# A gated FFN's down product split into three products of rounded terms and rests

## What was changed

`down` takes rounded terms and rests of both its operands and forms three products for each pair (`three`), where it made one plain float32 product. ScalarE writes the rounded terms by copies into float32r tiles (`hidden_high` for the masked values, `down_high` for the weights), VectorE the rests by subtractions (`hidden_low`, `down_low`). The tiles take SBUF of others: `HSH` and `HSL` lie where the transposes `PT0` and `PT1` come later, so the first use of those waits for the last `down`; `wdH` takes the place of the fourth `hb` and of the first attention's gains, so `hb` has three buffers, freed by the rests and not by `down`. The order of steps in the lists of all engines, and of the loads and the spills, is another; the number of the TensorE's `keep_busy` steps stays.

```diff
-                     [("P0", [P, 4, 2, 4, 32], F32), ("P1", [P, 4, S], F32),
-                      ("PT0", [P, 2, 4, 2, 4, 32], F32), ("PT1", [P, 2, 4, 2, 4, 32], F32)])
+                     [("HSH", [P, 8, S], F32R), ("HSL", [P, 8, S], F32R)],
+                     [("PT0", [P, 2, 4, 2, 4, 32], F32), ("PT1", [P, 2, 4, 2, 4, 32], F32),
+                      ("P0", [P, 4, 2, 4, 32], F32), ("P1", [P, 4, S], F32)])
...
-                      ("keep", [P, 4, S], BF16), ("hb2", [P, 4, S], F32), ("hb3", [P, 4, S], F32),
+                      ("keep", [P, 4, S], BF16), ("hb2", [P, 4, S], F32), ("wdA", [P, 4, D], F32R),
...
         r8 = overlay([("wd", [P, 8, D], F32)],
+                     [("wdL", [P, 8, D], F32R)],
                      [("dnT", [P, 6, D], F32)])
         r6 = overlay([("simn0", [P, TT, S], F32), ("gamma", [P, S], F32), ("beta", [P, S], F32), ("outS", [P, S], F32R)],
+                     [("wdB", [P, 4, D], F32R)],
...
-                if w == 2:
+                if w == 0:
                     sp.wait_ge(ffn_D, NB)
...
             def silu(u, c):
 
                 act.wait_ge(ffn_G, 2 * u + c + 1)
-                if u >= 4 and c == 0:
-                    act.wait_ge(ffn_D, u // 2 - 1)
+                if u >= 3 and c == 0:
+                    act.wait_ge(hs_lo, u - 2)
...
+            def down_high(c):
+                if c == 0:
+                    act.wait_ge(ld_wd, 16)
+                    act.wait_ge(w_lo, 8)
+                else:
+                    act.wait_ge(x_done, NB)
+                act.activation(wdH[c][:], wd[:, 4 * c:4 * c + 4, :], ACT.Copy).then_inc(wd_hi, 1)
+
+            def hidden_high(u):
+
+                act.wait_ge(ffn_hs, u + 1)
+                act.wait_ge(*((ffn_D, u // 2) if u >= 2 else (x_done, NB)))
+                act.activation(HSH[:, 4 * (u % 2):4 * (u % 2) + 4, :], hb[u % 3][:], ACT.Copy).then_inc(hs_hi, 1)
...
+            def hidden_low(u):
+                dve.wait_ge(hs_hi, u + 1)
+                k = slice(4 * (u % 2), 4 * (u % 2) + 4)
+                dve.tensor_tensor(HSL[:, k, :], hb[u % 3][:], f32(HSH[:, k, :]), ALU.subtract).then_inc(hs_lo, 1)
+
+            def down_low(c):
+                dve.wait_ge(wd_hi, c + 1)
+                dve.tensor_tensor(wdL[:, 4 * c:4 * c + 4, :], wd[:, 4 * c:4 * c + 4, :], f32(wdH[c][:]), ALU.subtract).then_inc(wd_lo, 1)
...
             def pt_low(w):
+                if w == 0:
+                    dve.wait_ge(ffn_D, NB)
...
             def groups():
                 dve.wait_ge(ld_idx, 32)
+                dve.wait_ge(ffn_D, NB)
...
             def down(b, it):
                 if it == 0:
-                    pe.wait_ge(ffn_hs, 2 * b + 2)
+                    pe.wait_ge(hs_lo, 2 * b + 2)
                     if b == 0:
-                        pe.wait_ge(ld_wd, 16)
+                        pe.wait_ge(wd_lo, 2)
                     else:
                         pe.wait_ge(x_done, 4 + b)
-                for j in range(8):
-                    last = pe.matmul(bank[:, 6, it * D:(it + 1) * D], hb[(2 * b + j // 4) % 4][:, j % 4, it * P:(it + 1) * P],
-                                     wd[:, j, :], start=(j == 0), stop=(j == 7))
+                rows = slice(it * P, (it + 1) * P)
+                last = three(bank[:, 6, it * D:(it + 1) * D], [(HSH[:, j, rows], HSL[:, j, rows], wdH[j // 4][:, j % 4, :], wdL[:, j, :])
+                                                               for j in range(8)])
...
             product(2, 0)
-            fold_low("M3")
-            groups()
-            compare(1)
+            hidden_low(0)
             product(2, 1)
-            ln_low(6)
-            select(1)
-            ln_start(7)
+            down_low(0)
+            down_low(1)
             apply(1)
+            product(3, 0)
+            fold_low("M4")
+            hidden_low(1)
```

More of the change, by code:

```diff
@@ L175, in two_layers @@
         cosT, sinT, kNrot, cosN, sinN = (r5[k] for k in ("cosT", "sinT", "kNrot", "cosN", "sinN"))
-        hb = [r4[f"hb{i}"] for i in range(4)]
+        hb = [r4[f"hb{i}"] for i in range(3)]
+        wdH, wdL = [r4["wdA"], r6["wdB"]], r8["wdL"]
         ab, near, g2, g3, far, keep = (r4[k] for k in ("ab", "near", "g2", "g3", "far", "keep"))
@@ L226, in two_layers @@
         dummy_set = sem("dummy_set")
+        wd_hi, wd_lo, hs_hi, hs_lo = (sem(k) for k in ("wd_hi", "wd_lo", "hs_hi", "hs_lo"))
         dn_hi, dn_lo, at_lo = sem("dn_hi"), sem("dn_lo"), sem("at_lo")
@@ L311, in _ @@
             key_load()
+            x_load(1)
             ident_load()
-            x_load(1)
             x_load(2)
+            w_load(0)
             kr_load(0)
+            qr_load(0)
+            kcq_load(0)
             gain_load()
-            w_load(0)
-            qr_load(0)
+            qr_load(1)
             x_load(3)
-            kcq_load(0)
+            qr_load(2)
             w_load(1)
[L322 to L325, removed]
             wq_load(0)
[L327 to L338, removed]
             qr_load(3)
             index_load()
+            wq_load(1)
+            wo_load(0)
+            kcq_load(1)
+            w_load(2)
+            wo_load(1)
+            wq_load(2)
+            kr_load(1)
+            w_load(3)
+            kr_load(2)
             wq_load(3)
+            wo_load(2)
             kr_load(3)
+            wd_load()
+            kcq_load(2)
+            rope_key_load()
             kcq_load(3)
+            wo_load(3)
             sp.wait_ge(fT, NP)
@@ L392, in _ @@
             fetch(1)
-            router_load()
             fetch(2)
             spill(3)
-            down_load(0)
-            expert_load(0)
-            expert_load(1)
             fetch(3)
             spill(4)
-            expert_load(2)
+            router_load()
+            expert_load(0)
+            fetch(4)
+            spill(5)
+            expert_load(1)
+            expert_load(2)
+            spill(6)
+            expert_load(3)
+            fetch(5)
+            down_load(0)
+            fetch(6)
+            expert_load(4)
+            spill(7)
             down_load(1)
-            expert_load(3)
-            fetch(4)
-            expert_load(4)
             expert_load(5)
[L407 to L410, removed]
             down_load(2)
[L412 to L415, removed]
             fetch(7)
             spill(8)
+            expert_load(6)
             fetch(8)
+            expert_load(7)
             spill(9)
-            down_load(4)
             spill(10)
-            down_load(5)
             fetch(9)
@@ L428, in _ @@
             fetch(12)
+            down_load(4)
             spill(13)
+            down_load(5)
             spill(14)
+            fetch(13)
             down_load(6)
-            down_load(7)
-            fetch(13)
             fetch(14)
             spill(15)
+            down_load(7)
             fetch(15)
@@ L525, in _ @@
             ln(8)
-            ln(9)
             rope(0, 0)
@@ L529, in _ @@
             rope(0, 2)
+            ln(9)
             rope(0, 3)
+            ln(10)
+            rope(1, 0)
             scale(0)
+            rope(1, 1)
             scale(1)
-            ln(10)
             scale(2)
-            rope(1, 0)
-            rope(1, 1)
             scale(3)
@@ L561, in _ @@
             scale(17)
+            rope(3, 0)
+            rope(3, 1)
+            scale(18)
             rope(3, 2)
-            scale(18)
             scale(19)
+            scale(20)
             rope(3, 3)
-            scale(20)
             scale(21)
@@ L747, in _ @@
             kvT_high(0)
+            kv_high(1)
             out_high(0)
+            w_high(0)
             ln_high(1)
-            w_high(0)
-            kv_high(1)
+            kvT_high(1)
+            fold_out("G0")
+            sim_normalise(0)
+            ln_normalise(2)
             out_high(1)
[L753 to L756, removed]
+            fold_out("T0")
             sim_softmax(0)
-            fold_out("T0")
+            fold_out("G1")
             ln_high(2)
+            sim_normalise(1)
+            out_high(2)
             ln_normalise(3)
[L761 to L765, removed]
+            sim_softmax(1)
             ln_high(3)
             ln_normalise(4)
-            sim_softmax(1)
+            w_high(1)
             fold_out("M0")
             ln_high(4)
+            fold_out("T1")
+            sim_normalise(2)
+            w_high(2)
+            out_high(3)
             fold_out("N0")
-            fold_out("T1")
-            out_high(3)
-            sim_normalise(2)
+            fold_out("N1")
+            sim_softmax(2)
             fold_out("G2")
-            fold_out("N1")
             fold_out("N2")
-            sim_softmax(2)
+            silu(0, 0)
+            sim_normalise(3)
             fold_out("G3")
-            silu(0, 0)
-            fold_out("N3")
-            sim_normalise(3)
             w_high(3)
             silu(0, 1)
+            fold_out("T2")
+            fold_out("M1")
```

(376 more changed lines are left out.)

156 lines of the change are left out of this document (74 added, 82 removed).

## The computation

```python
def _L0_ffn_ref(x, w_gate, w_up, w_down):          # x: 4x256x256, w_gate, w_up: 256x1024, w_down: 1024x256
    def _sparsify_2to4(h):                          # keep the 2 largest magnitudes of each 4 neighbours
        g = h.reshape(B, S, I // 4, 4)
        _, idx = jax.lax.top_k(jnp.abs(g), 2)
        mask = (pos == idx[..., 0:1]) | (pos == idx[..., 1:2])
        return (g * mask.astype(g.dtype)).reshape(B, S, I)
    h = silu(einsum('bsh,hi->bsi', x, w_gate)) * einsum('bsh,hi->bsi', x, w_up)
    return einsum('bsi,ih->bsh', _sparsify_2to4(h), w_down)
...
x = x + _L0_xattn_ref(_layernorm(x), ctx_512, ...)
x = x + _L0_ffn_ref(_layernorm(x), L0_ffn_w_gate, L0_ffn_w_up, L0_ffn_w_down)
x = x + _L1_xattn_ref(_layernorm(x), ctx_512, ...)
x = x + _L1_ffn_ref(_layernorm(x), ...)
```

## The kernel as it stood

| what | value |
|---|---|
| time, median of 3 runs | 317.06 us (316.66 to 319.02) |
| the profiled execution's own time | 316.16 us |
| its span in the profile | 314.4 us |
| TensorE matmul (PE) busy | 306.6 us, 98% |
| weight loads (PEld), overlapping PE | 268.8 us, 86% |
| VectorE (DVE) busy | 239.5 us, 76% |
| ScalarE (ACT) busy | 189.7 us, 60% |
| GpSimd (POOL) busy | 106.8 us, 34% |
| chain that ended last | PE 88%, DVE 4%, DMA 3%, POOL 2% |
| mean granted TensorE clock | 0.989 |

### Profiler output for the unedited kernel

The page is one execution under the profiler, slowest core; times in us unless marked ns, Lnnn a source line. Parts: engine busy times, 40 slices in busy tenths (PEclk is TensorE's granted clock), DMA queues, the critical chain, the costliest instruction groups (busy, mean ns, idle before and its releaser), DMA issues.

```text
span 314.4 us, 6679 instructions
## 1 busy us (share of the span) xinstructions
PE 306.6 (98%) x2344; PEld 268.8 (86%) x2344; DVE 239.5 (76%) x562; ACT 189.7 (60%) x493; POOL 106.8 (34%) x230
## 2 busy tenths in 40 slices
PE   8889999999999999999999999999999999999995
PEld 8668799989999998888787878887778789999994
DVE  3898787994487998898856886878785475978763
ACT  2579676523425355668874698687765562767641
POOL 1263211030010452696775668354556001000000
PEclk9969999999999999999999999999999999999999
DMA  7999794000000300317777573174536200000001
GB/s 185 241 325 294 254 323 137 0 4 0 2 0 2 83 2 1 137 78 204 200 195 211 140 229 102 57 211 146 187 115 188 69 0 1 19 18 19 17 33 35
DMA packets 26479, 35.06 MB, mean 112 GB/s; under 512 B 7116, under 2 KB 20877, under 8 KB 26318
## 3 DMA queue, kind: packets, MB, share of 16 engines
q1 hardware_dynamic: 26446, 34.63, 36.7%
HBM read 25.19 MB, written 9.44 MB: 110 GB/s over the span
## 4 chain that ended last, share of the span: by engine, by line
PE 88%; DVE 4%; DMA 3%; POOL 2%; SPq 1%; issue 1%; ACT 1%; DVEq 0%; POOLq 0%
PE bank L1519 33%; PE bank L1753 9%; PE bank L1673 9%; PE bank L1743 8%; PE bank L1710 8%; PE bank L1723 4%; PE bank L1806 4%; DMA stage<-in_wgu 3%; PE bank L1633 2%; PE bank L1543 2%; PE bank L1809 2%; POOL P L509 2%; PE bank L1793 2%; PE bank L1610 1%; PE bank L1596 1%
## 5 line engine op out<-in xcount | busy, mean ns | idle before, releaser
L509 POOL TENSOR_SCALAR P<-P,rowrcp 128x256 f32<-128x256 f32 x128 | 59.9, 487 | 43.9 <-DVE rowrcp L1172 43.0
L707 ACT ACTIVATE P<-bank,negmax 128x256 f32<-128x256 f32 x128 | 59.0, 478 | 21.1 <-DVE negmax L1176 10.5
L1176 DVE TENSOR_REDUCE negmax<-bank 128x4 f32<-128x1024 f32 x32 | 38.5, 1210 | 4.0 <-PE bank L1710 3.9
L1519 PE MATMUL bank<-XH,WH 128*128 128x256 f32 x128 | 38.2, 298 | 0.0
L1519 PE MATMUL bank<-XL,WH 128*128 128x256 f32 x128 | 36.1, 282 | 0.0
L1519 PE MATMUL bank<-XH,WL 128*128 128x256 f32 x128 | 36.1, 282 | 0.0
L1743 PE MATMUL bank<-PT,KVN 128*64 128x256 f32 x256 | 31.2, 385 | 0.0
L1753 PE MATMUL bank<-NN,ctx 128*128 128x256 f32 x128 | 29.3, 383 | 0.0
L1673 PE MATMUL bank<-wd,hb 128*128 128x256 f32 x128 | 28.8, 381 | 0.0
L1753 PEld LDWEIGHTS bank<-NN,ctx 128*128 128x128 f32 x128 | 23.8, 190 | 3.6
L1673 PEld LDWEIGHTS bank<-wd,hb 128*128 128x128 f32 x128 | 23.9, 190 | 3.5 <-issue 0.4
(11 more groups left out here) (149 smaller groups left out, 790.2 us busy)
## 6 DMA issues: line engine op xcount, KB each, us to landing
spill_area<-T SPq DMA_DIRECT2D x16, 512.0 KB, 2.8
PT<-spill_area SPq DMA_DIRECT2D x64, 128.0 KB, 3.0
stage<-in_wgu SPq DMA_DIRECT2D x4, 512.0 KB, 9.8
woT<-in_woT SPq DMA_DIRECT2D x4, 512.0 KB, 8.8
wq<-in_wq SPq DMA_DIRECT2D x4, 512.0 KB, 10.5
kcqT<-in_kcqT SPq DMA_DIRECT2D x4, 384.0 KB, 11.0
stageM<-in_gup SPq DMA_DIRECT2D x16, 96.0 KB, 2.7
X<-in_x SPq DMA_DIRECT2D x4, 256.0 KB, 4.2
```

The source lines that it names most:

```text
L509: last = pool.tensor_scalar(at, at, rowrcp[:, u % 4, h:h + 1], 1.0, ALU.mult, ALU.mult)
L707: last = act.activation(Pb[1][:, h, :] if u % 2 else Pb[0][:, :, :, h, :], at, ACT.Exp, bias=negmax[:, u % 4, h:h + 1], accum_out=rowsum[: ...
L1176: dve.tensor_reduce(negmax[:, u % 4, :], bank[:, 2 * (u % 2):2 * (u % 2) + 2, :].rearrange("p a (h s) -> p (a h) s", h=2), AX.X, ALU.max, ...
L1519: last = pe.matmul(dst, a, m, start=(n == 0), stop=(n == 3 * len(pairs) - 1))
```

## Forecast, written ahead of the run

TensorE was taken as the bound from 60 to 120 us. The old 317.06 us, less 4.3 for cheaper products, plus 1 for VectorE's subtractions, gave 313.8 us, with 309.5 to 319.5 us in 8 of 10 cases.

## Timing with the edit

Change in run time: +0.92%.

The changed kernel took 319.89 us (median of 4 runs, 318.82 to 321.14), the kernel before 316.86 us beside it. The ratio is 1.0092, with a 95% interval of 1.0049 to 1.0136: slower by 3.0 us, and outside the predicted range of 309.5 to 319.5 us. The profiled execution took 318.82 us, its span is 317.1 us.

What follows compares the result with a forecast made beforehand.

Steps and rivals of the forecast that it cites:

- TensorE is the bound in the FFN: From 60 to 120 us TensorE is busy in every slice at full clock, its matmuls waiting only behind other matmuls.
- three rounded products are 0.067 us cheaper than a plain one: In the down product, three rounded products take 0.36 us against 0.427 us for a plain one, sparing TensorE 4.3 us.
- The subtractions fill VectorE and eat about 1 us: Ten added VectorE subtractions, 12.7 us against 12.3 us free over 60 to 120 us, cost perhaps 1 us of the gain.
- The reordered loads and lists elsewhere: Changed order of loads and instruction lists outside the down product: put at zero, spread 2 us either way.
- The way to the other side: Filled VectorE delivers products and rests late, gate, up and down matmuls wait; 4 + 4 us TensorE idle, end at 321 us.

## Looking back

### Why the prediction was wrong

The main cause: the kernel became slower because the opening, whose loads and lists the change had reordered, leaves TensorE idle. From 20 to 28 us TensorE was busy for 8.00 us with 52 matmuls before, and for 4.09 us with 27 after, over 45 us ahead of the first down product. With only the loads and the opening put back into the old order the changed kernel took 317.36 us, as long as the kernel before (ratio 1.0007, interval 0.9991 to 1.0023) where the full change had 1.0092: 2.7 us. The kernel before with only the new opening took 323.15 us (ratio 1.0229), with the same idle stretch, 4.18 us busy and 27 matmuls. Loads and lists were put back together, so no run separates them; no wait of TensorE, VectorE, ScalarE or GpSimd between 10 and 60 us of the changed kernel ends with a load, which speaks for the lists. It is not one step alone: with the one swap undone that made a layer norm late (on GpSimd and ScalarE), the idle time of the stretch fell from 3.9 to 1.5 us, yet the kernel took 321.24 us, no less than the changed one.

The steps of the prediction:

- *TensorE is the bound in the FFN, and three rounded products are 0.067 us cheaper than a plain one, 4.3 us over 64.* Right. In the changed kernel the triples took 0.36 us each, and with the plain product put back alone the kernel took 323.97 us, 4.1 us more (2.5 to 5.7 by the intervals). The Trainium skill, in "FP8 and Floating Point Precision" under "TensorE Precision Notes", says that true FP32 takes 4 passes through the array. This trace agrees roughly: 0.427 us for a plain product against 0.12 us for a rounded one, 3.6 times.
- *The subtractions fill VectorE and eat about 1 us.* The size fits what was measured, which cannot be told from nothing: VectorE went from 29.05 to 37.58 us busy of the 40 us from 60 to 100 us, a subtraction took 1.21 us (1.27 forecast), and the cost is 0.9 us, within 0 to 2 us. With the eight subtractions of the masked values cut to 4 elements a row the kernel took 320.49 us, no less than the changed one; with all ten cut and the old opening put back 316.4 us, against 317.36 with the old opening alone, within overlapping intervals.
- *The reordered loads and lists elsewhere: zero, with 2 us either way.* This is the step that failed. The products' saving of 4.1 us and the loss of 3.0 us measured make 7.1 us lost, all but the subtractions' part of it in steps that were given the price zero; putting the opening back alone won 2.7 us. The diff reordered the loads and the opening's steps on TensorE, ScalarE and VectorE (on GpSimd a single pair), and the prediction read no row of it.
- *The way to the other side: VectorE filled to the brim holds up the FFN, 321 us.* The time came near by coincidence, the mechanism did not happen: TensorE was busy 40.00 of the 40 us from 60 to 100 us, where VectorE was fullest.

Where the 7.1 us lie, the profiled executions show in the main. Over its whole span TensorE is idle for 317.10 - 303.56 = 13.54 us in the changed kernel and for 314.40 - 306.62 = 7.78 us before, 5.8 us more. Of these, 4.6 us lie between 20 and 60 us and 1.3 us between 100 and 140 us, two stretches in which the kernel before had no idle time. The run that put the opening back up to about 35 us still had 2.2 us of idle time between 20 and 60 us, half of it one wait of 1.1 us where the two orders meet; that fits the 2.7 us that it won back. From 100 to 140 us the first scores wait for the rests of the queries, and the transposes for GpSimd's normalised probabilities. These waits stayed when VectorE was relieved (with the old opening, 1.5 us idle with the subtractions and 1.2 us without), so its load is not their main cause; an attempt to order the handover otherwise, with the old opening up to about 55 us, moved them and took 319.42 us, so what would remove them stays open. About 1 us is not assigned, less than the spread of the measured saving.

The clock in the opening explains why fewer idle microseconds did not help in the run with the swap. There the granted clock was 0.50, the level of 1.2 GHz, all through 20 to 28 us, after TensorE had waited 2.3 us for ScalarE just before; in the changed kernel it was 0.89 over the same stretch. The Trainium skill ("TensorE: Matmul & The Clock Gate", Part 1) says that the array's clock is throttled by default and that activity releases it; the rows show both levels and the wait ahead of the low one. But the changed kernel had a wait of 2.0 us at the same step, with a low stretch behind it that was over sooner (0.57 from 20 to 22 us, 1.00 from 22 to 28 us), so why the clock stayed low for longer in the other run is open. What it cost shows in the totals: over the whole execution TensorE's idle time fell from 13.5 to 11.8 us, while its busy time for the same 2408 matmul records rose from 303.6 to 307.7 us, at a mean granted clock of 0.973 against 0.989.

### What to carry to other kernels

When a change comes with rewritten instruction lists, price the lists as a change of their own, above all where they are dense with dependent short steps such as an opening: look at what each engine's list puts ahead of the step that the bound engine needs next. Count matmuls started per stretch beside the idle time, as a stretch at half clock looks busy: here 31 matmuls filled 6.5 of 8 us at half clock. And an engine filled by added work need not become the bound: here VectorE was busy 94% of the time from 60 to 100 us, TensorE did not wait there at all, and the added work cost between nothing and 2 us.

### What was not expected of the hardware

With the layer norm's step moved forward by that one swap, TensorE was busy 6.54 of the 8 us from 20 to 28 us and ran 31 matmuls; in the changed kernel it was busy 4.09 us and ran 27. Busy time was 60% more, the matmuls 15% more, at a granted clock of 0.50 against 0.89.
